# Attention over edge pairs: eleven pairs between product and weighing, joins over one more step, tile numbers from a table by pair

**Trace summary.** How to read it: one execution, slowest core, us unless ns; L and a number is a source line. 1 busy time by engine, 2 the same in 40 slices (tenths; PEclk the granted TensorE clock), 3 DMA queues, 4 the chain that set the end, 5 groups by cost and what they waited for, 6 DMA issues and landing times.

```text
span 3345.4 us, 47991 instructions
## 1 busy us (share of the span) xinstructions
PE 2561.6 (77%) x10110; PEld 1620.8 (48%) x10111; DVE 1921.4 (57%) x5153; ACT 943.1 (28%) x2558; POOL 1293.9 (39%) x1595
## 2 busy tenths in 40 slices
PE   1057777775997877777777776777779999989997
PEld 0034434443775655555555554333336665446654
DVE  5866666664665348888888886677750004550003
ACT  0012222221001345555545541355520003550000
POOL 0747777776552045555555540000002220004442
PEclk7578788887998989999999996788889999999999
DMA  3034432223883156666555551133324441007786
GB/s 108 0 120 109 109 107 96 100 98 114 258 257 119 48 169 161 158 160 159 160 155 158 159 141 74 59 124 127 130 89 145 142 141 52 0 1 239 256 283 219
DMA packets 311977, 443.75 MB, mean 133 GB/s; under 512 B 178515, under 2 KB 217393, under 8 KB 310999
## 3 DMA queue, kind: packets, MB, share of 16 engines
q0 software_dynamic: 100144, 332.85, 32.5%
q1 hardware_dynamic: 207640, 105.25, 11.3%
q10 hardware_dynamic: 3982, 3.24, 0.3%
HBM read 326.29 MB, written 121.27 MB: 134 GB/s over the span
## 4 chain that ended last, share of the span: by engine, by line
PE 48%; DVE 17%; issue 11%; POOL 9%; DMA 8%; ACT 6%; SPq 1%; DVEq 0%; POOLq 0%; ACTq 0%
PE PSA L981 16%; POOL tab_m L484 6%; PE PSA L1078 5%; DMA tab_m<-arena,posi 5%; PE PSA L1079 4%; PE PSA L1068 3%; PE PSA L1185 3%; PE PSA L1069 3%; PE PSA L936 3%; PE PSA L961 2%; PE PSA L1187 2%; DMA arena<-tab_m 2%; DVE oh L1457 2%; ACT arena L835 1%; ACT PSA L837 1%
## 5 line engine op out<-in xcount | busy, mean ns | idle before, releaser
L527 POOL DMA_DIRECT2D arena<-tab_A x375 | 201.4, 537 | 1087.3 <-PE PSA L981 626.1
L512 POOL DMA_INDIRECT arena<-tab_kv,srci x464 | 440.0, 948 | 362.4 <-DVE work L1652 261.4
L484 POOL DMA_INDIRECT tab_m<-arena,posi x464 | 452.6, 976 | 180.5 <-issue 104.6
L1008 PE MATMUL PSA<-arena,ohT 128*128 x928 | 369.3, 491 | 46.9 <-DVE arena L1432 25.8
L1432 DVE TENSOR_SCALAR arena<-PSA,rec 128x256 f32<-128x256 f32 x464 | 223.9, 482 | 180.5 <-DMA tab_m<-arena,posi 170.0
L673 ACT COPY ohT<-PSA 128x128 f32<-128x128 f32 x464 | 123.0, 265 | 627.4 <-PE PSA L999 622.2
L981 PE MATMUL PSA<-arena 128*128 128x384 f32 x1000 | 281.3, 446 | 6.9 <-DMA arena<-tab_A 6.9
L981 PE MATMUL PSA<-arena,Q 128*128 128x384 f32 (+1 forms) x1000 | 277.1, 437 | 3.4 <-DMA arena<-tab_A 2.4
L1185 PE MATMUL PSA<-S,oh 128*128 128x320 bf16 x544 | 190.1, 350 | 98.5 <-ACT PSA L837 56.5
L1078 PE MATMUL PSA<-work,S 128*128 128x280 f32 x464 | 182.0, 476 | 88.6 <-issue 60.3
L961 PE MATMUL PSA<-arena,oh 128*128 128x256 f32 x896 | 210.2, 388 | 50.0 <-DVE oh L1457 47.5
(11 more groups left out here) (358 smaller groups left out, 4431.5 us busy)
## 6 DMA issues: line engine op xcount, KB each, us to landing
arena<-tab_A POOLq DMA_DIRECT2D x375, 320.0 KB
tab_A<-arena SPq DMA_DIRECT2D x125, 320.0 KB, 2.1
arena<-tab_m SPq DMA_DIRECT2D x224, 129.0 KB, 3.3
arena<-tab_m POOLq DMA_DIRECT2D x224, 129.0 KB
cells<-tab_m SPq DMA_DIRECT2D x544, 1.0 KB
rec<-tab_rec SPq DMA_DIRECT2D x464, 6.5 KB
tab_m<-arena,posi POOLq DMA_INDIRECT x464
arena<-tab_kv,srci POOLq DMA_INDIRECT x464
```

Source lines behind the costliest of these rows:

```text
L484: pool.indirect_dma_start(tab_m[0:E, :], bass.IndirectOffsetOnAxis(ap=posi[:, t:t + 1], axis=0), G[:, t % GR, :MW], None, bounds_check=E - ...
L512: pool.indirect_dma_start(arena[:, slot * KW:(slot + 1) * KW], None, tab_kv, bass.IndirectOffsetOnAxis(ap=srci[:, t:t + 1], axis=0)).then_ ...
L527: pool.dma_start(AB[:, i % NA, :], tab_A[i % NK // NB, i % NB]).then_inc(ab_in[i % NA], 16)
L1008: pe.matmul(PS[4 + r % PR][:, 0:D], ohT[:, r % 4, :], X[:, ds(tile * D, D)], start=True, stop=True).then_inc(s_("send_sel"), 1)
```

**Timings so far.**

| what | value |
|---|---|
| median of 3 runs | 3342.83 us (3341.45 to 3348.26) |
| the profiled execution | 3347.09 us, its span 3345.4 us |
| TensorE, VectorE, ScalarE, GpSimd busy over the span | 77%, 57%, 28%, 39% |
| attention: first to last start of the product (L1550, 232 times) | 1222.9 to 2004.9 us |
| product, score, weighing, sum added: mean of one | 684, 684, 700, 440 ns |

**Task.**

```python
q = (nfeat @ Wq.T).reshape(n, HEADS, HEAD_DIM) / SCALING
k = (nfeat @ Wk.T).reshape(n, HEADS, HEAD_DIM)
v = (nfeat @ Wv.T).reshape(n, HEADS, HEAD_DIM)
attn = jnp.einsum('ehd,ehd->eh', k[src], q[dst])
attn = attn + attn_bias
m = jax.ops.segment_max(attn, dst, num_segments=n)
a = jnp.exp(attn - m[dst])
s = jax.ops.segment_sum(a, dst, num_segments=n)
a = a / s[dst]
out = jax.ops.segment_sum(v[src] * a[:, :, None], dst, num_segments=n)
return out.reshape(n, FEAT) @ Wo.T
```

**Modification.** The lag between product and weighing grows from ten steps to eleven. The ring of one-hots grows from 14 pairs to 15; the ring of K and V rows stays at 14. The join's steps move: on VectorE the maxima go from the middle of the join's first step to its end, behind the weighing and the sum, the carries go behind the score of the second step, and the shares go from the second step to the third. On TensorE the ends by head go one step later, the carries and the turning of the shares go behind the pair's sum, and the latter one step later; on ScalarE the exponentials, the shares and the rescale go a step later each. The tile numbers that TensorE and VectorE load into registers come from a table with one entry a pair, so eight of them last for eight pairs rather than four. Some small tiles move to other memory.

```diff
--- before.py
+++ after.py
@@ -24,7 +24,8 @@
 AHEAD = WIN * U
 GRP = 16
 SLOTS_KV = 28
-LAG = 10
+LAG = 11
+OHN = 15
 GT = 5
 GW = GT * P
 GH = GW // 2
@@ -189,7 +190,7 @@
         ACCW = D + H + NREL
         acc = sb("acc", [P, NB * ACCW])
         Q = sb("Q", [P, NB * D])
-        S = sb("S", [P, T * H])
+        S = sb("S", [P, T * H + P])
         rec = sb("rec", [P, T * RECW], I32)
         recf = rec[:, :].bitcast(F32)
         rec3 = rec[:, :].rearrange("p (t c) -> p t c", c=RECW)
@@ -239,8 +240,10 @@
         iota_i = workf[:, 0:512].bitcast(I32)
         iota_f = sb("iota_f", [P, 512])
         dstl = sb("dstl", [P, T])
-
-        rows4 = sb("rows4", [1, 4 * T], I32)
+        pair_tile = iota_f[0:1, P:P + NP].bitcast(I32)
+
+        rows8 = sb("rows8", [H, 4 * T], I32)
+        rows4 = rows8[0:1, :]
         bs_row = [rows4[:, 0:T], rows4[:, T:2 * T]]
         as_row = [rows4[:, 2 * T:3 * T], rows4[:, 3 * T:4 * T]]
         b_first = rows4[:, T:T + T2]
...
@@ -307,20 +310,22 @@
         HMT = triP[0:H, :]
         mask16 = sb("mask16", [P, GRP])
         neg16 = sb("neg16", [P, GRP])
-        Dm = sb("Dm", [P, 2, GRP])
-        fe = sb("fe", [P, 2, GRP])
+        small_at = 8 * P + 2 * FW
+        Dm = spare[:, small_at:small_at + 2 * GRP].rearrange("p (a t) -> p a t", a=2)
+        fe = spare[:, small_at + 2 * GRP:small_at + 4 * GRP].rearrange("p (a t) -> p a t", a=2)
...
         OHR = SLOTS_KV // 2
-        ohr = S[:, 0:OHR * 2 * P].rearrange("p (u j n) -> p u j n", j=2, n=P)
-        by_group = S[0:H, OHR * 2 * P:OHR * 2 * P + 4 * GROUPS].rearrange("p (k g) -> p k g", k=4)
+        ohr = S[:, 0:OHN * 2 * P].rearrange("p (u j n) -> p u j n", j=2, n=P)
+        at_group = T + 2 * T2 + NK
+        by_group = rows8[:, at_group:at_group + 4 * GROUPS].bitcast(F32).rearrange("p (k g) -> p k g", k=4)
         ncont, nF0, brk = by_group[:, 0, :], by_group[:, 1, :], by_group[:, 2:4, :]
-        assert OHR * 2 * P + 4 * GROUPS <= T * H
+        assert OHN * 2 * P <= T * H + P and at_group + 4 * GROUPS <= 4 * T
         ohTr = oh[:, :, :].rearrange("p (u j) n -> p u (j n)", j=2)
         tabs_ = ohT[:, :, :].rearrange("p (u j) n -> p u j n", j=2)
         prod_row = gru[0:1, 0:T]
@@ -533,12 +538,12 @@
         class Tiles:
 
 
-            def __init__(self, eng, k):
-                self.eng, self.k, self.held = eng, k, None
+            def __init__(self, eng, row):
+                self.eng, self.row, self.held = eng, row, None
 
             def at(self, t, r):
                 if r % U == 0:
-                    self.held = loaded(self.eng, bs_row[self.k], t, NB - 1)
+                    self.held = loaded(self.eng, self.row, t, NB - 1)
                 return self.held[r % U]
 
         @block.sync
@@ -724,13 +729,13 @@
                 act.copy(WO[c], WT[:, c, WCOL["wo"]:WCOL["wo"] + D]).then_inc(s_("wo_kept"), 1)
 
             def pair_onehots(u):
-                if u >= OHR:
-                    act.wait_ge(s_("a_sum"), u - OHR + 1)
+                if u >= OHN:
+                    act.wait_ge(s_("a_sum"), u - OHN + 1)
                 for j in range(2):
                     act.activation(tabs_[:, u % 2, j], iota_f[:, 0:P], ACT.Abs, bias=dstl[:, 2 * u + j:2 * u + j + 1],
                                    scale=-1.0).then_inc(s_("a_abs"), 1)
                 act.wait_ge(s_("a_abs"), 2 * u + 2)
-                act.activation(ohr[:, u % OHR], tabs_[:, u % 2], ACT.Relu, bias=ones[:, 0:1], scale=-1.0
+                act.activation(ohr[:, u % OHN], tabs_[:, u % 2], ACT.Relu, bias=ones[:, 0:1], scale=-1.0
                                ).then_inc(s_("a_oh"), 1)
 
             def pair_turned(u):
@@ -786,21 +791,23 @@
             for s in range(-3, NP + LAG + 2):
                 g, r = s // GP - 1, s % GP
                 joined = 0 <= g < GROUPS
+                if joined and r == 3:
+                    shares_out(g)
                 if s + 1 >= 0 and s + 1 < NP:
                     pair_turned(s + 1)
                 if s + 3 < NP:
                     pair_onehots(s + 3)
-                if r == 3 and 0 <= g + 1 < GROUPS:
+                if r == 4 and 0 <= g + 1 < GROUPS:
                     nodes_in(g + 1)
-                if r == 5 and 0 <= g + 1 < GROUPS:
+                if r == 6 and 0 <= g + 1 < GROUPS:
                     nodes_out(g + 1)
                 if 0 <= s - LAG < NP:
                     pair_tail(s - LAG)
                 if joined and r == 1:
                     factors(g)
+                if joined and r == 2:
                     exponentials(g)
-                    shares_out(g)
-                if joined and r == 2:
+                if joined and r == 3:
                     rescale_out(g)
 
             def n2_turned(b, r, turn):
@@ -999,7 +1006,7 @@
                     pe.transpose(PS[r % 2][:, 0:P], oh[:, r, :], ident[:, :]).then_inc(s_(name + "_ohT"), 1)
                 return stage
 
-            tiles = Tiles(ET.PE, 0)
+            tiles = Tiles(ET.PE, bs_row[0])
 
             def pick_rows(t, r, turn):
                 tile = tiles.at(t, r)
@@ -1052,15 +1059,18 @@
 
 
             pe.wait_ge(s_("n1_kv"), NB)
+            pe.wait_ge(s_("a_tab"), 1)
+            tiles_of_pairs = Tiles(ET.PE, pair_tile)
+            warm_w, warm_x = ident[:, 0:P // 2].bitcast(BF16), iota_f[:, 0:256].bitcast(BF16)
             def pair_turn(u):
                 pe.wait_ge(s_("a_oh"), u + 1)
                 if u > 1:
                     pe.wait_ge(s_("a_ohT"), u - 1)
-                pe.transpose(PS[u % 2][:, 0:P], ohr[:, u % OHR, 0], ident[:, :])
-                pe.transpose(PS[u % 2][:, P:2 * P], ohr[:, u % OHR, 1], ident[:, :]).then_inc(s_("a_turn"), 1)
+                pe.transpose(PS[u % 2][:, 0:P], ohr[:, u % OHN, 0], ident[:, :])
+                pe.transpose(PS[u % 2][:, P:2 * P], ohr[:, u % OHN, 1], ident[:, :]).then_inc(s_("a_turn"), 1)
 
             def pair_pick(u):
-                tile = tiles.at(2 * u, 2 * u % U)
+                tile = tiles_of_pairs.at(u, u % U)
                 pe.wait_ge(s_("a_ohT"), u + 1)
                 if u > 1:
                     pe.wait_ge(s_("a_prod"), u - 1)
@@ -1075,8 +1085,8 @@
                 if v > 1:
                     pe.wait_ge(s_("a_add"), v - 1)
                 ps = PS[4 + v % 2][:, 0:WW]
-                pe.matmul(ps, ohr[:, v % OHR, 0], sums_in[:, v % 2, 0], start=True, stop=False)
-                pe.matmul(ps, ohr[:, v % OHR, 1], sums_in[:, v % 2, 1], start=False, stop=True
+                pe.matmul(ps, ohr[:, v % OHN, 0], sums_in[:, v % 2, 0], start=True, stop=False)
+                pe.matmul(ps, ohr[:, v % OHN, 1], sums_in[:, v % 2, 1], start=False, stop=True
                           ).then_inc(s_("a_sum"), 1)
 
             def turn_nodes(g):
@@ -1118,18 +1128,20 @@
                     pair_turn(s + 2)
                 if s + 1 >= 0 and s + 1 < NP:
                     pair_pick(s + 1)
-                if r == 4 and 0 <= g + 1 < GROUPS:
+                if r == 5 and 0 <= g + 1 < GROUPS:
                     turn_nodes(g + 1)
                 if joined and r == 0:
                     turn_scores(g)
+                if joined and r == 1:
                     ends_by_head(g)
-                if joined and r == 1:
-                    carries_out(g)
-                    turn_shares(g)
-                if joined and r == 2:
+                if joined and r == 3:
                     rescale(g)
                 if s - LAG >= 0:
                     pair_sum(s - LAG)
+                if joined and r == 1:
+                    carries_out(g)
+                if joined and r == 2:
+                    turn_shares(g)
 
             def n2_wo(b, r, turn):
                 pe.wait_ge(s_("n2_aTc"), b + 1)
@@ -1521,6 +1533,8 @@
             bl(dve.tensor_copy(b_end[:, 0:NK - 1], PS[6][0:1, 0:NK - 1]))
             dve.sem_inc(s_("b_rows"), 1)
             dve.sem_inc(s_("n1_free"), 1)
+            dve.tensor_copy(pair_tile, rows4[:, 0:T:2]).then_inc(s_("a_tab"), 1)
+            dve.wait_ge(s_("a_tab"), 1)
             link2(dve.tensor_copy(HMT.rearrange("p (t h) -> p t h", h=H), ident[0:H, None, 0:H].to_broadcast([H, GRP, H])))
             k1 = s_("n1_link")
             def n1_rows(b, r, turn):
@@ -1654,11 +1668,11 @@
                                   shares[:, g % 2, at:at + 2, :, None].to_broadcast([P, 2, H, HW]), ALU.mult
                                   ).then_inc(s_("a_weigh"), 1)
 
-            held = Tiles(ET.DVE, 0)
+            held = Tiles(ET.DVE, pair_tile)
 
             def pair_add(v):
                 g = v // GP
-                tile = held.at(2 * v, 2 * v % U)
+                tile = held.at(v, v % U)
                 if v > 0:
                     dve.wait_ge(s_("a_add"), v)
                 if v % GP == 0:
@@ -1684,18 +1698,18 @@
                     group_scores(g)
                 if s < NP:
                     pair_product(s)
+                if joined and r == 2:
+                    group_shares(g)
```

(19 more changed lines are left out.)

**Effect.** New time over old: 1.0108, so slower.

| | us |
|---|---|
| before, median of four executions | 3344.39 |
| changed, median of four (3371.89 to 3384.62) | 3383.50 |
| ratio | 1.0108, 95% interval 1.0094 to 1.0123 |
| changed, the profiled execution and its span | 3384.53, 3382.9 |

Nearly all of it lies in the attention. There the first product starts at 1223.1 us (1222.9 before), the last at 2041.6 us rather than 2004.9: 36.5 us longer, of a loss of 39. VectorE is busy no longer than before (1922.4 us over the span, 1921.4 before), so what grew on it is waiting.

A forecast was written before the change was run, and what follows sets the result against it. The prediction took VectorE in the attention, busy 85.5 of 100 us and otherwise waiting, as what the change acts on; 29 + 15 + 4 - 3 - 5 = 40 us less gave 3303 us, between 3275 and 3340.

The forecast's parts named there:

- The maxima moved behind the weighing and the sum: Attention joins, VectorE: pair work fills the wait in front of the maxima, taking back 1.0 of 1.36 us in 29 groups, 29 us.
- The pair sums go before the join's matmuls: Attention joins, TensorE: the longer spread allows this, taking back a third of VectorE's 44 us of waits for picks, 15 us.
- ScalarE's shares ahead of the copy for the next pick: Attention joins, ScalarE: putting the shares ahead of turning makes new short waits, a loss of 5 us.
- TensorE's clock: TensorE in the attention: the prediction names no change of clock and gives it no term in its sum.
- A gather has three steps left rather than four: K and V ring, 14 pairs: if loaded queues add a microsecond, plain steps stretch, 51 us, to 3354 us; slower had 0.12.
- Fewer register loads: Tile numbers loaded into registers in the attention: fewer loads give perhaps 4 us.
- the longer drain: End of the attention: one more step in the drain, a loss of 3 us.
- The steps between joins: Attention, plain steps: ScalarE's one-hots wait for the sum of the step before, every 2.66 us; that loop is untouched.

**Why the prediction was wrong.**

The kernel was forecast at 3303 us, 40 us faster, and took 3383.5 us, 39 us slower. The main cause is one part of the change: on TensorE, the carries and the turning of the shares were put behind the pair's sum. With those two put back ahead of the sum, and all else as changed, the kernel took 3303.2 us; so this part costs 80 us, and the rest of the change brings 41.

The starts of the products show where, as means over the third to the 28th of the 29 groups of eight steps:

| us | first two steps | next three | last three |
|---|---|---|---|
| before | 10.3 | 9.2 | 8.1 |
| changed | 7.2 | 13.8 | 8.0 |
| changed, with those two back ahead of the sum | 7.3 | 10.7 | 8.2 |

The gain of the change lies in the first two steps, and the order on TensorE leaves it alone. What the order costs lies in the next three, 3.1 us a group.

That the kernel with the order put back took just what was forecast is in part luck. Its gains are larger than forecast, and two waits of VectorE that were no term of the sum stand against them: 13.8 us for the node numbers and 11.7 us for the ends by head, from 1240 to 2000 us (12.4 and 10.8 us in the changed kernel).

- **The maxima moved behind the weighing and the sum take back 1.0 us a join, 29 us.** The wait was read rightly: VectorE's wait ahead of the maxima fell from 36.7 us to 0.2 us in 760 us of the attention, a little more than forecast.

- **The pair sums go before the join's matmuls, and VectorE gains 15 us of its waits for picks.** This step failed, and with it the forecast. The prediction asked what the sum gains by going first, and not what it waits for. In the join's second step the sum waits for a weighing that VectorE does after the carries; in the third, for one that it does after the shares and the score. TensorE runs its program in order, so a matmul that needs 0.4 us and had its data stood behind a sum that had not; TensorE's wait in front of the sums rose from 24.6 us to 99.4 us in 760 us. In the changed kernel's trace the carries were done at 1528.38 us and passed on by TensorE from 1530.19 us, and the exponentials were done at 1502.60 us and turned at 1506.18 us, with TensorE idle for 0.67 us and 1.4 us meanwhile. With the order put back, the carries of one join were done at 1502.64 us and passed on from 1502.69 us, the exponentials done at 1506.23 us and turned at 1506.29 us. In the changed kernel VectorE waited for both, 17.7 us and 26.4 us in 760 us, and the waits for picks stayed (44.2 us before, 45.2 after). With the order put back, those two waits were gone and the wait for picks fell to 22.2 us, more than the third that was forecast.

- **ScalarE's shares ahead of the copy for the next pick cost 5 us.** The place was seen, and the size is near: with the shares turned late ScalarE stood still in front of them for up to 4.0 us in a join, and TensorE then waited 7.5 us in 760 us for the copies behind them. It hangs on the step above: with the order put back ScalarE's wait is 0.6 us at most and TensorE's 0.3 us in all.

- **TensorE's clock** was put at nothing, without a reason. It was 0.94 of full speed from 1250 to 1920 us before and 0.85 after; in the half-speed stretches the sum's first matmul took 1.30 us rather than 0.71 to 0.74. The Trainium skill, page "TensorE: Matmul & The Clock Gate", part on the HAM clock gate, says that "the default state is throttled, and activity releases the throttle". This case's runs agree: with 22 matmuls a join put into the pauses, whose results nothing reads, and the late order kept, the clock was 0.99 and the kernel took 3323.6 us, 60 us less for more work. With the order put back and such matmuls added as well it took 3277.9 us. So the late order costs some 46 us with the clock held up, by its waits, and some 35 us more when the clock may fall. The clock is not a cause by itself, since it returns to 0.94 with the order; it makes a late matmul later. Why the late order lowers it is not shown. Nor was the kernel before run with added matmuls, so what its 0.94 costs it stays open.

- **A gather has three steps left rather than four, named as the strongest way to a slower time.** It does not come about: VectorE waited 0.9 us for gathers in 760 us of the changed kernel, and 3.2 us with the lag, the rings and the table changed alone, a kernel that took 3348.9 us, 0.13% more than before (0.03% to 0.23%). The wait does grow as the steps get shorter, to 5.7 us at 3303.2 us and 12.0 us at 3277.9 us.

- **Fewer register loads bring 4 us, the longer drain costs 3 us.** No run shows either by itself; with the lag, the rings and the table changed alone the two and the gathers together came to a loss of 4 us.

- **The steps between joins, of 2.66 us, stay.** Right for the last three steps of a group only, 8.1 us in all before and 8.0 after; there ScalarE's one-hots still wait for the sum of the step before in the same rhythm (1515.19 us, with the next at 1517.85 us). The fourth and fifth step, which the prediction counted as plain, took 2.9 and 2.7 us before and 4.6 and 4.0 us in the changed kernel, as means: the fourth has the wait for the late shares, and both end in waits for picks.

Undoing only one of the two moves on TensorE shows that neither is the whole: 3337.1 us with the carries back, 3338.7 us with the shares back, each about 45 us less than the changed kernel.

**What to carry to other kernels.**

When work is moved behind another item in an engine's program, ask what that item waits for, on which engine, and what stands ahead of it there; a small matmul whose data is ready belongs ahead of a big one that waits. What a move brings one engine (here 36 us less waiting on VectorE) can be lost again if the hand-overs that it needs are put last on the next. In a stage like this one, which TensorE fills to 77%, look at the granted clock of the stretch before and after: at the lower level a matmul that is late already takes longer as well, here 1.30 us rather than 0.74.

**What the runs showed of the hardware that was not expected.**

TensorE's clock fell from 0.94 to 0.85 with no more waiting on TensorE than before: its waits for other engines came to some 118 us in 760 us before, the longest 2.3 us, and to some 110 us after, the longest 2.5 us. Nor did the time lost go by the share of half speed alone. The kernel with the carries back ahead of the sum had a clock of 0.90, the one with the shares back 0.88, and they took the same time within 2 us. Matmuls that compute nothing made two kernels faster, by 60 us at a clock of 0.85 and by 25 us at 0.94.
